# Decoder kernel: the state-space block's inverse transforms, modulation, norms and feed-forward in one stage, and its sparse attention rewritten

## The diff under test

In the sparse attention the mask comes into the scores' PSUM bank as a first matmul (identity times mask row), on which the head products are added. ACT, not DVE, scales the scores into SBUF (`take_scores`), negates the largest, and multiplies by the text mask (`weights_of`). The mark is gone: ACT takes exponents of all scores and of the scores after striking out (`exponents_left`), and POOL subtracts the second from the first. DVE keeps the four rounds, the sum and the reciprocal, these after the second round of the next tile. On PE and ACT the two halves of film t-4 stand around sums t-3.

In the convolution the splits of the input and of the spectra go by halves (odd and even), and `high(q-1)` stands after all six banks of step q. From the inverse transforms on, one stage `convolve_and_feed` takes the place of seven (convolution, e_f2, e_n2, e_ff, e_n3, e_a2, n5). Tiles u, u+4, u+8, u+12 make group u: when its inverse groups are done, it is modulated, normed and transposed (`turn`) while PE goes on with the next; then `up` and `down` per group; the outer norm, the addition into X and the next block's norm go by pieces as well (the last group in two pieces). The norm weights of e_n2 are applied by ACT while it empties the transposes. SP loads feed-forward weights, X and router weights in the stage. One clearing of semaphores moves from before e_f2 to before the convolution.

```diff
                     if t >= 2:
-                        pe.wait_ge(s_read, t - 1)
+                        pe.wait_ge(s_moved, t - 1)
+                    if t == 0:
+                        pe.wait_ge(masks, 1)
+                    for bank in range(2):
+                        pe.matmul(scores_of(t)[:, bank, :, :], K.identb[:], mrow[:, b:b + 1, :].to_broadcast([P, 2, CL]),
+                                  start=True, stop=True)
                     for h in range(XH):
...
+                                         KT[h * XD:(h + 1) * XD, b * CL:(b + 1) * CL], start=False, stop=True,
+                                         skip_group_check=True)
...
-                for t in range(2, TT):
-                    scores(t)
+                for t in range(1, TT + 2):
+                    if 2 <= t + 1 < TT:
+                        scores(t + 1)
                     if t >= 4:
-                        film_of(t - 4)
+                        film_of(t - 4, 0)
                     if t >= 3:
                         sums(t - 3)
-                    turn(t - 2)
-                    kernel_sums(t - 2)
-                kernel_sums(TT - 2)
-                kernel_sums(TT - 1)
-                film_of(TT - 4)
-                sums(TT - 3)
-                film_of(TT - 3)
+                    if t >= 4:
+                        film_of(t - 4, 1)
+                    if t >= 2:
...
+                def take_scores(t):
+                    act.wait_ge(s_ready, t + 1)
+                    if t >= 2:
+                        act.wait_ge(picked, PICKS * (t - 2) + 2 * XH)
+                    for bank in range(2):
+                        last = act.mul(sc[:, t % 2, bank:XH:2, :], scores_of(t)[:, bank, :, :], XD ** -0.5)
+                    last.then_inc(s_moved, 1)
...
+                def exponents_left(t):
+                    act.wait_ge(picked, PICKS * (t + 1))
+                    for h in range(XH):
+                        x = left[:, t % 2, h, :]
+                        last = act.activation(x, x, ACT.Exp, bias=neg[:, t % 2, h:h + 1])
+                    last.then_inc(l_done, 1)
...
+                take_scores(0)
+                for t in range(TT + 2):
+                    if 1 <= t <= TT:
+                        exponents_left(t - 1)
+                    if t < TT:
+                        negate(t)
+                        exponents(t)
+                    if t + 1 < TT:
+                        take_scores(t + 1)
+                    if t >= 6 and t % 4 == 2:
+                        take_kernel(t // 4 - 1)
+                    if t >= 4:
+                        take_film(t - 4, 0)
+                    if 3 <= t:
+                        take_sums(t - 3)
+                    if t >= 4:
+                        take_film(t - 4, 1)
+                    if 1 <= t <= TT:
+                        weights_of(t - 1)
                     if t >= 2:
                         take_turned(t - 2)
-                    if t >= 6 and t % 4 == 2:
-                        take_kernel(t // 4 - 1)
...
                         dve.wait_ge(e_done, t - 1)
-                    for bank in range(2):
-                        last = dve.scalar_tensor_tensor(out=s2[:, bank:XH:2, :], in0=scores_of(t)[:, bank, :, :],
-                                                        scalar=XD ** -0.5,
-                                                        in1=mrow[:, b:b + 1, :].to_broadcast([P, 2, CL]),
-                                                        op0=ALU.mult, op1=ALU.add)
-                    last.then_inc(s_read, 1)
...
-                    dve.tensor_tensor(mk[:, t % 2, :, :], left[:], s2, ALU.not_equal).then_inc(mk_ready, 1)
-                    dve.wait_ge(mk_ready, t + 1)
-                    if t:
-                        denominators(t - 1)
+                            if h == 0:
+                                dve.wait_ge(picked, done + XH)
+                            dve.match_replace(rest[:, h, :], best[:, h, :], s2[:, h, :] if n == 0 else rest[:, h, :],
+                                              -3.0e38).then_inc(picked, 1)
+                        if n == 1 and t:
+                            denominators(t - 1)
...
+                    pool.wait_ge(l_done, t + 1)
+                    pool.tensor_tensor(mk[:, t % 2, :, :], ex[:, t % 2, :, :], left[:, t % 2, :, :],
+                                       ALU.subtract).then_inc(mk_ready, 1)
...
+                for to, source in [x[:2] for x in router]:
+                    sp.dma_start(to, source).then_inc(route_loaded, 16)
+                for q in range(2):
+                    sp.wait_ge(xd, NBK * (FB - 1 + q))
+                    table(1, q)
+                sp.wait_ge(abd, 2 * FB)
+                sp.dma_start(gcol, g("g_ffn").rearrange("(c p) -> p c", p=P), allow_slow_non_contiguous=True).then_inc(c_loaded, 16)
+                sp.dma_start(bcol, g("b_ffn").rearrange("(c p) -> p c", p=P), allow_slow_non_contiguous=True).then_inc(c_loaded, 16)
+                sp.dma_start(b1t, g("b1").rearrange("(t p) -> p t", p=P), allow_slow_non_contiguous=True).then_inc(c_loaded, 16)
+                sp.dma_start(w1, g("W1").rearrange("(c p) n -> p c n", p=P)).then_inc(w_loaded, 16)
+                sp.dma_start(w2, g("W2").rearrange("(c p) n -> p c n", p=P)).then_inc(w_loaded, 16)
+                for q in range(2, FB):
+                    sp.wait_ge(bd, 2 * (q - 1))
+                    table(1, q)
+                sp.dma_start(b2t, row(g("b2"))).then_inc(v_loaded, 16)
+                sp.dma_start(g3, row(g("g_norm_out"))).then_inc(v_loaded, 16)
+                sp.dma_start(beta3, row(g("b_norm_out"))).then_inc(v_loaded, 16)
+                sp.dma_start(K.X[:].rearrange("p (b t) d -> p b (t d)", b=B),
+                             K.scratch.rearrange("b (p t) d -> p b (t d)", p=P)).then_inc(x_back, 16)
+                sp.wait_ge(x_back, 16)
...
+                inverse(0, 0)
+                inverse(0, 1)
+                pe.wait_ge(ev, (FB + 1) * NBK)
+                inverse(1, 0)
+                inverse(1, 1)
+                turn(0)
+                inverse(2, 0)
+                inverse(2, 1)
+                turn(1)
+                inverse(3, 0)
+                inverse(3, 1)
+                turn(2)
+                up(0)
+                turn(3)
+                up(1)
+                down(0)
+                up(2)
+                down(1)
+                up(3)
+                turn_result(0)
+                down(2)
+                turn_result(1)
+                down(3)
+                for i in range(2, len(pieces)):
+                    turn_result(i)
...
+                def high(q):
+                    for odd in range(2):
+                        act.wait_ge(abd, 2 * q + odd + 1)
+                        act.copy(H[:, q, 2 * odd:2 * odd + 2, :], ab[:, 2 * odd:2 * odd + 2, :]).then_inc(hd, 1)
...
-                        if q and n == 3:
-                            high(q - 1)
+                    if q:
+                        high(q - 1)
                 high(FB - 1)
+                inner(0)
+                act.wait_ge(c_loaded, 48)
+                inner(1)
+                take_turned(0)
+                inner(2)
+                take_turned(1)
+                inner(3)
+                take_turned(2)
+                gelu(0)
+                take_turned(3)
+                gelu(1)
+                gelu(2)
+                outer(0)
+                last_norm(0)
+                gelu(3)
+                outer(1)
+                take_result(0)
+                last_norm(1)
+                outer(2)
+                take_result(1)
+                last_norm(2)
+                outer(3)
+                outer(4)
+                take_result(2)
+                last_norm(3)
+                last_norm(4)
+                take_result(3)
+                take_result(4)
...
+                def result(m, odd):
+                    n = 2 * m + odd
+                    ts = slice(odd * FB + m, TT, TB)
+                    u, film = U[:, ts, :], film_out[:, ts, :]
+                    dve.tensor_tensor(u, u, per_tile(drow[:], B), ALU.mult).then_inc(skipped, 1)
+                    dve.tensor_tensor(film[:, :, D:2 * D], film[:, :, D:2 * D], K.XN[:, ts, :], ALU.add).then_inc(plussed, 1)
+                    dve.wait_ge(skipped, n + 1)
+                    dve.wait_ge(bd, n + 1)
+                    dve.tensor_tensor(u, u, py[:, odd, :].rearrange("p (b d) -> p b d", b=B), ALU.add).then_inc(ba, 1)
+                    dve.wait_ge(ba, n + 1)
+                    dve.tensor_tensor(u, u, film[:, :, 0:D], ALU.mult).then_inc(scaled, 1)
+                    dve.wait_ge(scaled, n + 1)
+                    dve.wait_ge(plussed, n + 1)
+                    dve.tensor_tensor(u, u, film[:, :, D:2 * D], ALU.add).then_inc(filmed, 1)
+
...
+                def into_x(i):
+                    tiles = pieces[i]
+                    x = U[:, of(tiles), :]
```

(14 more changed lines are left out.)

556 lines of the change are left out of this document (308 added, 248 removed).

## The program it belongs to

```python
Q = (x_text @ Wq).reshape(Bb, Tt, H, DH); K = (x_vision @ Wk).reshape(Bb, Gg, H, DH)
scores = jnp.einsum('bthd,bghd->bhtg', Q, K) / np.sqrt(DH)          # 4 heads, 154 context rows
scores = jnp.where(vision_mask[:, None, None, :], scores, -jnp.inf)
topv, topi = jax.lax.top_k(scores, K_TOP)                            # 32 of 154
probs = jax.nn.softmax(topv, axis=-1)
attn = jnp.zeros_like(scores).at[bi, hi, ti, topi].set(probs)
c_t = jnp.einsum('btg,bgd->btd', attn.mean(axis=1), x_vision @ Wv) * text_mask[..., None]
x = layernorm(x_text, g_norm_in, b_norm_in)
scale_in, shift_in = jnp.split(c_t @ W_film_in + b_film_in, 2, axis=-1)
x = x * (1.0 + mod_gate * scale_in) + mod_gate * shift_in
y = s4d(x, ...)                                                      # convolution along time, by FFT, + x * D_skip
scale_out, shift_out = jnp.split(c_t @ W_film_out + b_film_out, 2, axis=-1)
y = y * (1.0 + mod_gate * scale_out) + mod_gate * shift_out
xt = x_text + y
h = layernorm(xt, g_ffn, b_ffn)
h = jax.nn.gelu(h @ W1 + b1, approximate=False) @ W2 + b2
return layernorm(xt + h, g_norm_out, b_norm_out)
```

## Where the time went without the edit

| | us |
|---|---|
| runs of the kernel | 2601.34, 2604.66, 2606.47 (median 2604.66) |
| the profiled execution | 2606.15 |
| its span in the trace | 2604.6 |
| PE busy / DVE / ACT / POOL in the span | 1972.7 / 1599.8 / 1042.6 / 769.2 |
| mean granted TensorE clock | 0.868 of 2.4 GHz |

### Its profile

One profiled execution on the slowest core, in us unless ns is written; L12 is line 12 of the kernel. 1 busy time (PEld: TensorE's weight loads), 2 busy tenths in 40 slices (PEclk: granted clock), 3 DMA queues, 4 the chain that ended last, 5 costly groups with the idle time before them and its releaser, 6 DMA issues. The chain is left out here.

```text
span 2604.6 us, 39133 instructions
## 1 busy us (share of the span) xinstructions
PE 1972.7 (76%) x14401; PEld 1017.3 (39%) x14401; DVE 1599.8 (61%) x3003; ACT 1042.6 (40%) x1890; POOL 769.2 (30%) x987
## 2 busy tenths in 40 slices
PE   6688888887479987899999834887376792479991
PEld 3343435225222244223333312443142461268981
DVE  3777744685358864788888447995584207265442
ACT  3367763343014443677777622222320312144330
POOL 3123320352224432676474202332000000522225
PEclk9799988898779988899999966777698896599995
DMA  5100001000100003000000141000111100452113
GB/s 185 61 25 26 26 8 31 1 1 2 35 0 1 1 13 131 31 27 34 30 31 33 48 135 56 2 2 2 41 62 36 67 0 5 137 175 97 50 46 105
DMA packets 79900, 117.12 MB, mean 45 GB/s; under 512 B 17815, under 2 KB 57763, under 8 KB 78181
## 3 DMA queue, kind: packets, MB, share of 16 engines
q1 hardware_dynamic: 71125, 102.72, 11.6%
q0 software_dynamic: 3664, 9.32, 1.3%
q10 hardware_dynamic: 4928, 2.62, 0.4%
HBM read 80.23 MB, written 34.14 MB: 44 GB/s over the span
## 5 line engine op out<-in xcount | busy, mean ns | idle before, releaser
L1208 DVE TENSOR_REDUCE a_mx<-a_SM 128x2 f32<-128x1024 f32 x256 | 299.7, 1216 | 66.6 <-PE a_SM L1088 66.3
L1191 ACT ACTIVATE a_P<-a_ring 128x512 f32<-128x512 f32 x512 | 289.6, 597 | 107.9 <-PE a_ring L1110 107.3
L907 DVE TENSOR_REDUCE a_mx<-a_SM 128x2 f32<-128x1024 f32 (+1 forms) x192 | 175.9, 951 | 52.4 <-PE a_SM L777 27.9
L893 ACT ACTIVATE a_P<-a_ring 128x512 f32<-128x512 f32 (+3 forms) x384 | 170.9, 504 | 83.7 <-PE a_ring L808 81.7
L1110 PE MATMUL a_ring<-a_Q,a_K 98*128 98x512 bf16 (+1 forms) x512 | 181.1, 392 | 17.8 <-DMA a_Q<-a_MS 15.7
L1129 PE MATMUL a_OP<-a_P,a_V 128*32 128x256 f32 (+1 forms) x1792 | 157.5, 423 | 13.1 <-issue 6.3
L750 POOL TENSOR_SCALAR_AFFINE_SELECT a_P<-a_P 128x128 f32<-128x128 f32 (+1 forms) x256 | 76.4, 306 | 207.3 <-ACT a_P L893 205.6
L3205 POOL CAST work<-work 128x512 bf16<-128x512 f32 x92 | 74.3, 847 | 209.0 <-PE experts_py L3294 194.5
L3374 DVE TENSOR_TENSOR experts_hl<-work 128x512 bf16<-128x512 f32 x92 | 83.8, 968 | 78.8 <-POOL work L3205 78.8
L3278 PE MATMUL experts_ph<-experts_x,experts_w1h 128*128 128x256 bf16 x736 | 127.1, 276 | 3.4 <-DVE experts_x L3368 1.7
L1110 PEld LDWEIGHTS a_ring<-a_Q,a_K 98*128 98x128 bf16 (+1 forms) x512 | 42.9, 102 | 159.6 <-issue 84.0
(11 more groups left out here) (579 smaller groups left out, 4466.4 us busy)
## 6 DMA issues: line engine op xcount, KB each, us to landing
work<-L_ffn_W SPq DMA_DIRECT2D x16, 1024.0 KB, 6.6
conv_tab<-dft_tables SPq DMA_DIRECT2D x8, 1024.0 KB, 4.9
bias_hankel<-bias_rows SPq DMA_DIRECT2D x16, 448.0 KB, 6.1
a_K<-a_k_parts SPq DMA_DIRECT2D x96, 64.0 KB
a_Q<-a_q_parts SPq DMA_DIRECT2D x96, 64.0 KB
expert_rows<-zeros SPq DMA_DIRECT2D x1, 5888.0 KB, 23.0
experts_x<-expert_rows SPq DMA_DIRECT2D x23, 256.0 KB, 3.0
...
```

The source lines that it names most:

```text
L893: act.activation(Pr[:, s % 2, u, j, c0:N], ring[:, bank("scores", 4 * s + x), c0:N], ACT.Exp).then_inc(exp_done, 1)
L907: dve.tensor_reduce(mx[:, g % 2, qt, k0 // N, :], SM[:, c % 2, :, 0:kn], AX.X, ALU.max).then_inc(mx_read, 1)
L1191: act.activation(Pr[:, s % 2, u, j, :], ring[:, bank("scores", 4 * s + x), :], ACT.Exp, scale=scale).then_inc(exp_done, 1)
L1208: dve.tensor_reduce(mx[:, g % 2, qt, k0 // N, :], SM[:, c % 2, :, :], AX.X, ALU.max).then_inc(mx_read, 1)
```

## Timing with the edit

The kernel now needs 4.0% less time.

The changed kernel takes 2502.82 us (median of four runs, 2497.2 to 2504.46), the kernel before beside it 2605.56: a ratio of 0.9600, 95% interval 0.9585 to 0.9615. The forecast was 2508 in a range of 2488 to 2545. The profiled execution took 2501.9, with a span of 2500.3 against 2604.6, so 104.3 us have to be found between the two traces; the sum had 96.5.

A forecast was written before the change was run, and what follows sets the result against it. DVE was taken to pace the sparse tiles, PE the feed-forward, nothing the stretch between convolution and feed-forward. Savings 28 + 4.5 + 5 + 3 + 32 + 24 = 96.5 us off 2606.15 gave 2509.7, median 2508, range 2488 to 2545.

The forecast's parts named there:

- Sparse attention: Sparse attention stage: DVE keeps only rounds, sum and reciprocal, 10.29 us a tile instead of 12.67; stage ends 28 us earlier.
- The coupling of 3 us: Sparse tiles: 3 us added because PE, needing 8.0 to 13.6 us a tile, lies on either side of DVE's 10.29.
- The tail: Sparse attention, from DVE's last round to ACT's last film copy: 31 us taken, against 39.2 before.
- The late start: Sparse attention's start: first scores stand behind other work in ACT's queue, so DVE's rounds start 13 us later.
- The first rival: PE becomes the bound of the sparse tiles, 13.6 us a tile at 1.2 GHz; 2553 us, chance 12%.
- Convolution start: Convolution's first forward matmul: splits by halves bring the operand earlier, then the table's load decides; 4.5 us gained.
- Forward pace: Convolution's third and fourth forward steps: rounding behind the last banks is covered, PE sets 15.6 us a step; 5 us gained.
- Before the first inverse sum: Convolution, ahead of the first inverse group: rounding and subtraction by halves save 3 of 7.2 us.
- Joint stage: First inverse sum to feed-forward's last sum: PE work of 158.7 us plus 2 of waiting, against 192.7; 32 us gained.
- The second rival: Joint stage overlaps less: PE waits for each norm's chain, 4 x 7.2 us and two outer chains; 2557 us, chance 8%.
- Tail: Last feed-forward sum to the router: serial chain of the last two pieces, 17.4 us against 41.4; 24 gained, at least 12.
- The third rival: Joint stage: waits inside PE's queue drop its clock to 1.2 GHz and it stays, +150 us; 2658 us, chance 3%.

## Review

### Why the prediction was right

The mechanism was right: every changed stage moved in the direction of its own term, DVE paces the sparse tiles, and PE runs through the joint stage with one wait. That the time came within 5.2 us is in part luck. The terms were 18.6 us too small in sum, 13 of them in the sparse attention, and 10.8 us of that were hidden by unchanged ends that happened to be longer in this execution.

- **Sparse attention, -28 forecast, -41 measured: the term most mis-sized.** Three parts of it. The tile was forecast at 10.29 and is 9.82, and 15 x 0.47 = 7 us. The rounds take 9.06 and not 9.25, because the stretch of 1590.17 to 1599.42 from which the 9.25 was read the earlier trace rows holds DVE's negation, which the change moves to ACT:

```profile
1591.18 0.17 DVE L2394 TENSOR_SCALAR e_att_neg<-e_att_top 128x4 f32<-128x4 f32 x1
```

  Sum with reciprocal add 0.76 and not 1.04, now that they lie between two rounds (why that is cheaper wasn't tried). The coupling of 3 us doesn't exist: no DVE wait for PE or ACT stands between the first tile's start and the last round. The tail is 29.3 us behind the last MAX8, where 33.3 was forecast; PE was at the fast level for most of it, at a granted clock of 0.94 and not 0.71 as before. The late start (13.1 forecast, 14.2 measured) was right, and moving the first scores gave 12.1 us of the stage back.
- **The first rival** fell. PE is busy 107.9 of 125 us, but with room in its clock. The mask products cost PE more than the forecast's 0.26 and 0.51 us, for which it had no row: 0.36 us at the fast level and 0.60 at a lower one (from the start of the two to the next matmul, 1592.92 and 1609.05), and still don't bound the tile. By the rule of the Trainium skill, "TensorE: Matmul & The Clock Gate", section "A second HAM failure mode: psum-queue depth-cycling", as the prediction priced it, the sum would have had 4 us more here. The trace has the mixed clock that the page speaks of (0.77 before, 0.88 after), but no pace that depends on it: with 0.88, 0.91 and 0.94 DVE's rounds span 154.1 us each time.
- **Convolution start**, -4.5 forecast, -3.4 measured. The table was named as what decides, and is; it lands later than taken. With the table there beforehand, 3.0 more come.
- **Forward pace**, -5 forecast and -5.7 measured. The forecast's place for it is right (steps 3 and 4, 18.09 to 15.60 us each), but the place of the rounding alone gives only 3 of it.
- **Before the first inverse sum**, -3 forecast, -3.1 measured: 4.1 us from the last products to the sum in place of 7.2.
- **Joint stage**, -32 forecast, -36 measured. One wait of 2.5 us in the first `up`, against 2. The term that was off is the transposing: 1.97 us for eight was a row behind a wait, in a stretch with a clock of 0.52 (2028 to 2037); inside a stream of matmuls the next one starts 0.88 us behind the first (1930.51 to 1931.39), so six sets of them take 6.5 us less. With that and the 2.5 the forecast's terms give 154.7 against 156.6. The table's load that delays the first gelu is this:

```profile
1960.54 0.76 ACT L2978 ACTIVATE work<-conv_k,conv_ksd 128x512 f32<-128x512 f32 x1
1961.32 1.28 ACT L2986 ACT_TABLE_LOAD   x1
1962.61 0.69 ACT L2986 ACTIVATE state_F<-conv_x,conv_ksd 128x512 f32<-128x512 f32 x1
```

  It costs 1.29 us from start to the next activation, against 1.30 in the earlier trace rows. The Trainium skill, "ScalarE: Activation LUTs", section "What ACT_TABLE_LOAD costs", gives 2.66 for a switch with its drain; by that the forecast's wait would have been 3.4 us. The load's own 1.28 us agree with the page, but no drain is seen on either side of it, neither here nor in the earlier trace rows.
- **The second rival** fell, and its price was about right: without cover PE waited 7.0 to 8.4 us per group, where it had 7.2.
- **Tail**, 17.4 forecast, 14.0 measured, inside the bounds of 12 to 24: pieces 3 and 4 overlap in part (ACT normalises piece 4 from 2074.97 while DVE adds piece 3 from 2074.85). No experiment takes this stretch apart; its 27 us rest on the two traces.
- **The third rival** was tried as far as this kernel allows: three waits of 8 us bring the clock to 0.80 over 60 us and cost some 5 us beyond the waits, not 150.
- **Not forecast**: ends outside the change. Here they took back 11 us, of which 4.6 are the start to the cast, which differs by more than that between two executions of one program, 4.5 the experts' loop, and 1.7 the router's matmuls, which took 3.64 us at a granted clock of 0.50 and not 1.92 at 1.00 as before.
